# Attention scores as one float32 product per head group instead of three rounded-part products

## The chip, the cores and the metric

The kernel runs on one core of one Trainium2 chip. Its time is the device time of one execution in microseconds (us), taken as the median of several runs. TensorE (PE in the rows) multiplies, VectorE (DVE), ScalarE (ACT) and GpSimd (POOL) do the elementwise work, SyncE (SP) issues most loads and stores. Each engine works through its own list of instructions in order and waits on semaphores, which are counters that other engines raise.

## What is computed

A block of cross attention followed by a mixture of experts, 32 batches of 128 rows with 128 features, all float32. With 16 heads of 8 features:

```python
q = layernorm(x) @ Wq.T + bq;  k = ctx @ Wk.T + bk;  v = ctx @ Wv.T + bv
atten = einsum('bqhd,bkhd->bhqk', q, k) / sqrt(8)          # per batch and head 128 x 128
atten = softmax(where(causal mask, -1e10, atten))
x = x + tanh(g_xattn) * (einsum('bhqk,bkhv->bqhv', atten, v) @ Wo.T + bo)
# then: layernorm, router over 8 experts, the best two of them per row,
# gelu(x @ up[e].T) @ down[e].T weighted and added, times tanh(g_ffn), added to x
```

## The kernel before

The work has four stages, one after the other on TensorE.

**Projections.** The 32 batches are taken in 8 chunks of 4 (`NC`, `CH`; 512 columns, `CW`). For a chunk, TensorE (`projections`) makes the values V (line 993, four products), the keys (line 995) and the queries (line 998), each of the last two a float32 product with 512 moving columns, and then transposes the context (line 980) and the normalised rows (line 986) of the next chunk. ScalarE (`queries_keys`) takes the keys and the queries out of PSUM into `KT` and `QT` and copies the two transposes into SBUF (lines 501 and 509). VectorE (`chunk_step`) makes the statistics of the next chunk (lines 640 to 648), the normalised rows (652 to 657) and, last, takes V out of PSUM (line 663). TensorE starts a chunk's V when the copied context (line 501) is there and the V and keys of the chunk before were taken out (lines 991, 1002, 1003).

`KT` and `QT` have two halves. The key is written twice: rounded to float32r into half `LEAD`, and in full into half `REST` (lines 517 and 518; queries lines 522 and 523). GpSimd (`split`, line 406) then subtracts the first from the second, so that `REST` holds what rounding left out.

**Attention.** Per batch, GpSimd (`spread`) copies the two parts of the queries (`Qx`, line 388) and lays out four masked copies of the two parts of the keys (`Kx`, line 389); VectorE does so for batch 0 (lines 865, 866). TensorE (`scores`) handles two head groups `pair = (g, g + 1)` at a time, each of four heads, each in a PSUM bank of its own and in 32 rows of the array of its own: eight small bfloat16 products put the causal mask into the two banks (line 1035), then six float32r products, 32 rows by 128 columns with 512 moving columns, add the scores (line 1040): lead x lead, rest x lead and lead x rest, the two groups in turn. There are 64 such pairs, two for each batch. VectorE takes the maxima (line 695), ScalarE the exponentials (line 544), TensorE transposes the probabilities (line 1050), ScalarE copies them (line 567), and TensorE multiplies them with V and with ones (`times_values`, line 1062: four tiles of 32 columns, side by side). A `step` on TensorE does the scores of batch i, the rest of the attention of batch i - 1 and the output product and routing of batch i - 2 (lines 1070, 1077, 1079). The order of each engine is written out by hand.

**Expert weights and routing**, and then the **experts**: blocks of 384 rows through lines 1180 and 1189. The experts reuse the buffers `Kx` and `Qx` for parts of their weights, and the `REST` halves of `QT` and `KT` for the transposed weights (`upT`, `downT`), after the attention.

Of the kernel before, what the change touches and what calls it, by code (L numbers as in the profile page):

```python
# [24 lines left out]
F32R = mybir.dt.float32r  # L25
# [3 lines left out]
ALU = mybir.AluOpType  # L29
ACT = mybir.ActivationFunctionType  # L30
AX = mybir.AxisListType

P = 128
# [6 lines left out]
NC = NB // CH  # L40
CW = CH * P
HG = 4
# [27 lines left out]
QSCALE = float(HD) ** -0.5  # L70
# [31 lines left out]
def flamingo_block(nc, x, ctx_in, g_xattn, g_ffn, wq, bq, wk, bk, wv, bv, wo, bo, rw, rb, up, down, rec, halves, out):  # L102
    ctx = ExitStack()
    with ctx:
# [3 lines left out]
        def sem(name):  # L108
            return ctx.enter_context(nc.semaphore(name))
# [8 lines left out]
        QT = sb("QT", [P, 2, NB * P])  # L118
        KT = sb("KT", [P, 2, NB * P])
        LEAD, REST = 0, 1  # L120
# [16 lines left out]
        Kx = sb("Kx", [P, 2, 2, HG, P], F32R)  # L137
        Qx = sb("Qx", [P, 2, 2, NG, P], F32R)

        AHEAD = 4  # L140
        up_parts = [x[:, p].rearrange("p a n k -> p a (n k)") for x in (Kx, Qx) for p in range(2)]
# [9 lines left out]
        nth_mask = sb("nth_mask", [P, HG])  # L151
        tri8 = sb("tri8", [P, NE, NE])
        b_col = sb("b_col", [P, 2])
        bq_s = sb("bq_s", [P, 1])
# [54 lines left out]
        warm_y = warm_all[:, 3:3 + PARTS]  # L209
        mask_ok = sem("mask_ok"); rest_ok = sem("rest_ok")  # L210

# [122 lines left out]
        def _(pool):  # L334
# [49 lines left out]
            def spread(b, p, used):  # L384

                if used is not None:
                    pool.wait_ge(s_ps, used)
                nc.gpsimd.tensor_copy(Qx[:, p, :, 0], QT[:, :, bass.ds(b * P, P)])  # L388
                nc.gpsimd.tensor_tensor(Kx[:, p], KT[:, :, bass.ds(b * P, P)].unsqueeze(2).to_broadcast([P, 2, HG, P]),  # L389
                                        nth_mask[:].unsqueeze(1).unsqueeze(3).to_broadcast([P, 2, HG, P]),  # L390
                                        ALU.mult).then_inc(kx_ok, 1)

            def own_columns(b, slot, done):

                if done is not None:
                    pool.wait_ge(pv_ps, done)
                nc.gpsimd.tensor_copy(own[1 + slot], V[:, bass.ds(b, 1), :].rearrange("p b (g j e) -> p (b g) j e", g=NG, j=HG)
                                      ).then_inc(slot_ok, 1)

            def split(c):  # L400

                at = bass.ds(c * CW, CW)
                for t, ok, ready in ((KT, k_ok, c + 1), (QT, q_ok, c + 2)):
                    pool.wait_ge(ok, ready)
                    pool.sem_inc(pool_went, 1)
                    nc.gpsimd.tensor_tensor(t[:, REST, at].bitcast(F32R), t[:, REST, at], t[:, LEAD, at],
                                            ALU.subtract).then_inc(rest_ok, 1)


# [33 lines left out]

            split(0)
            with pool.Fori(1, NC - 1) as c:
                split(c)
            pool.wait_ge(q_ps, NC - 1)
# [6 lines left out]
            spread(1, 1, None)  # L454
            split(NC - 1)
            pool.wait_ge(rest_ok, 2 * NC)
            pool.wait_ge(v_ok, NC)
# [37 lines left out]
        def _(act):  # L495
# [15 lines left out]
            def queries_keys(c, p, ahead):  # L511

                if ahead:
                    deviation(c + 1, 1 - p)
                at = bass.ds(c * CW, CW)
                act.wait_ge(k_ps, c + 1)
                nc.scalar.activation(KT[:, LEAD, at].bitcast(F32R), bank[3][:], ACT.Identity, bias=b_col[:, 1:2])
                nc.scalar.activation(KT[:, REST, at], bank[3][:], ACT.Identity, bias=b_col[:, 1:2]).then_inc(k_ok, 1)
                if ahead:
                    context_copy(c + 1, 1 - p)  # L520
                act.wait_ge(q_ps, c + 1)
                nc.scalar.activation(QT[:, LEAD, at].bitcast(F32R), bank[2][:], ACT.Identity, bias=bq_s[:, 0:1], scale=QSCALE)
                nc.scalar.activation(QT[:, REST, at], bank[2][:], ACT.Identity, bias=bq_s[:, 0:1],
                                     scale=QSCALE).then_inc(q_ok, 1)
                if ahead:
                    normalised_copy(c + 1, 1 - p)
# [107 lines left out]
        def _(dve):  # L634
# [222 lines left out]
            def steps(q, turn, placed, sent_chunks):  # L857
                for j in range(1, CH + 1):
# [3 lines left out]
            dve.wait_ge(q_ok, 2)  # L862
            dve.wait_ge(rest_ok, 2)
            dve.wait_ge(mask_ok, 1)
            nc.vector.tensor_copy(Qx[:, 0, :, 0], QT[:, :, 0:P])
            nc.vector.tensor_tensor(Kx[:, 0], KT[:, :, 0:P].unsqueeze(2).to_broadcast([P, 2, HG, P]),
                                    nth_mask[:].unsqueeze(1).unsqueeze(3).to_broadcast([P, 2, HG, P]),
                                    ALU.mult).then_inc(kx_first, 1)
# [94 lines left out]
            for c in range(NC):  # L963
                at = slice(CH * c, CH * c + CH)
# [8 lines left out]
        def _(pe):  # L973
            mm = nc.tensor.matmul
# [47 lines left out]
            def scores(b, p, g, first):  # L1022
# [9 lines left out]
                for r in range(0, P, 32):  # L1032
                    for h, mask in zip(pair, (causal, causal_next)):
                        t = (r + 32 * (h - g)) % P
                        mm(bank[h][r:r + 32, :], ident_b[t:t + 32, t:t + 32], mask[t:t + 32].unsqueeze(1).to_broadcast([32, HG, P]),  # L1035
                           start=True, stop=False, skip_group_check=True)
                for q_part, k_part in ((LEAD, LEAD), (REST, LEAD), (LEAD, REST)):
                    for h in pair:
                        rows = slice(32 * h, 32 * h + 32)
                        m = mm(bank[h][:], Qx[rows, p, q_part, 0], Kx[rows, p, k_part].rearrange("p h k -> p (h k)"),  # L1040
                               start=False, stop=(k_part == REST), skip_group_check=True)
                        if k_part == REST:
                            m.then_inc(s_ps, 1)

# [172 lines left out]
```

## Time and profile before

| | |
|---|---|
| median of 3 runs | 468.97 us (468.71 to 469.57) |
| the profiled execution | 467.67 us |
| its span, first to last instruction | 465.9 us |
| projections, TensorE's V of chunk 0 to the first mask product | 11.8 to 49.4 us |
| attention | 49.4 to about 292 us |
| expert weights, routing | about 292 to 322 us |
| experts and the sum | about 322 to 466 us |

The profile is of one execution. An instruction is named by its line in the kernel, the engine, and what it writes and reads. "PEld" are TensorE's weight loads; TensorE's float32 products show as two records each, float32r and bfloat16 products and transposes as one. What a row tells of idle time stands in brackets: how long the engine had been idle before, and what ended it.

### The profile page before, as it was taken

What the parts mean: (1) busy time and instruction counts of PE and PEld (TensorE: products, weight loads), DVE (VectorE), ACT (ScalarE), POOL (GpSimd) and SP (SyncE); (2) the same over time, 40 slices, a digit from 0 to 9 for tenths busy, and PEclk for the clock granted to TensorE, in tenths of its full rate; (3) what the DMA queues carried; (4) which work ended last, traced back from release to release, by engine and by line L of the source; (5) the groups of instructions that cost most, each with busy time, mean ns of one, the idle gap of its engine ahead of it and who ended that gap; (6) DMA issues with size and microseconds to landing.
All of it is one profiled execution on the core that took longest, in us unless ns stands there. A gap on an engine that the chain in (4) does not pass through costs nothing.

```text
span 465.9 us, 14997 instructions
## 1 busy us (share of the span) xinstructions
PE 416.7 (89%) x4886; PEld 327.4 (70%) x4886; DVE 330.6 (71%) x1136; ACT 308.7 (66%) x890; POOL 260.4 (56%) x318
## 2 busy tenths in 40 slices
PE   2988699999999999999999998657999999999940
PEld 2655367676676767676666766556999999999940
DVE  3888547678889888898898997673556565454547
ACT  1677789999998989998989988271433343344310
POOL 5346934434268477485683945773555655555550
PEclk9999799999999999999999999676999999999985
DMA  4338400000000000000000100123433323322299
GB/s 130 118 109 244 164 1 3 2 4 1 3 20 32 0 25 25 13 24 12 18 30 0 37 16 32 56 70 79 116 95 109 93 77 99 104 81 76 75 304 290
DMA packets 43142, 32.46 MB, mean 70 GB/s; under 512 B 4465, under 2 KB 38770, under 8 KB 43106
## 3 DMA queue, kind: packets, MB, share of 16 engines
q1 hardware_dynamic: 34306, 20.20, 15.8%
q0 software_dynamic: 4576, 9.71, 6.0%
q10 hardware_dynamic: 4224, 2.10, 1.5%
q8 instruction: 19, 0.31, 0.3%
q14 instruction: 17, 0.14, 0.1%
HBM read 18.50 MB, written 13.50 MB: 69 GB/s over the span
## 4 chain that ended last, share of the span: by engine, by line
PE 77%; DVE 10%; issue 4%; ACT 4%; DMA 3%; POOL 1%; DVEq 0%; SPq 0%; ACTq 0%; POOLq 0%
PE bank L1062 14%; PE bank L1189 13%; PE bank L1050 12%; PE bank L1040 11%; PE bank L1180 11%; PE bank L1035 4%; PE bank L1165 2%; PE bank L1077 2%; PE bank L1070 1%; ACT probs L544 1%; DMA halves<-probs,ids 1%; DVE rows_sb L657 1%; DMA KT<-halves 1%; DVE x_all L966 1%; PE bank L1079 1%
## 5 line engine op out<-in xcount | busy, mean ns | idle before, releaser
L544 ACT ACTIVATE probs<-bank,nmax 128x128 f32<-128x128 f32 x512 | 144.5, 401 | 17.6 <-DVE nmax L695 17.6
L488 POOL DMA_INDIRECT halves<-probs,ids x75 | 73.1, 975 | 61.5 <-DVE probs L958 42.9
L625 ACT ACTIVATE rows_sb<-bank 128x384 f32<-128x384 f32 x100 | 49.2, 492 | 84.8 <-PE bank L1180 82.3
L695 DVE TENSOR_REDUCE nmax<-bank 128x4 f32<-128x512 f32 x128 | 82.8, 685 | 30.1 <-PE bank L1040 29.4
L423 POOL DMA_INDIRECT records<-record,places x64 | 63.1, 986 | 47.0 <-DVE places L822 31.1
L567 ACT COPY probsT<-bank 128x512 f32<-128x512 f32 x128 | 76.6, 628 | 5.3 <-PE bank L1050 4.1
L1189 PE MATMUL bank<-KT,rows_sb 128*128 128x128 f32 x600 | 71.1, 275 | 0.0
L1050 PE MATMUL bank<-ident,probs 128*128 128x128 f32 x512 | 70.8, 282 | 0.0
L1189 PEld LDWEIGHTS bank<-KT,rows_sb 128*128 128x128 f32 x600 | 69.0, 192 | 0.0
L1050 PEld LDWEIGHTS bank<-ident,probs 128*128 128x128 f32 x512 | 55.6, 142 | 18.2 <-issue 16.8
L1040 PE MATMUL bank<-Kx,Qx 32*128 32x512 f32 x384 | 62.5, 429 | 0.0
L389 POOL TENSOR_TENSOR Kx<-KT,nth_mask 128x1024 fp32r<-128x1024 f32 x31 | 58.7, 1894 | 0.0
L1062 PE MATMUL bank<-probsT,columns 128*32 128x128 f32 x1024 | 54.0, 283 | 1.0 <-ACT probsT L567 0.9
L1062 PE MATMUL bank<-probsT,ones_slot 128*32 128x128 f32 x1024 | 51.7, 274 | 0.0
L388 POOL CAST Qx<-QT 128x256 fp32r (+1 forms) x31 | 12.5, 403 | 61.1 <-PE bank L1040 61.0
L1040 PEld LDWEIGHTS bank<-Kx,Qx 32*128 32x128 f32 x384 | 31.3, 185 | 17.7 <-issue 14.7
L1062 PEld LDWEIGHTS bank<-probsT,columns 128*32 128x32 f32 x1024 | 21.1, 108 | 21.4 <-ACT probsT L567 9.8
L1180 PE MATMUL bank<-blkT,Qx 128*128 128x384 f32 x168 | 33.0, 344 | 0.0
L1062 PEld LDWEIGHTS bank<-probsT,ones_slot 128*32 128x32 f32 x1024 | 30.8, 111 | 0.0
L700 DVE RECIPROCAL rden<-bank 128x128 f32<-128x128 f32 x32 | 30.3, 946 | 0.0
L1035 PE MATMUL bank<-causal,ident_b 32*32 32x512 bf16 x256 | 26.1, 388 | 3.9 <-issue 2.0
L1180 PEld LDWEIGHTS bank<-blkT,Qx 128*128 128x128 f32 x168 | 28.9, 188 | 0.0
(171 smaller groups left out, 651.5 us busy)
## 6 DMA issues: line engine op xcount, KB each, us to landing
w_raw<-records SPq DMA_DIRECT2D x26, 207.0 KB
x_all<-in_x SPq DMA_DIRECT2D x8, 256.0 KB, 2.9
rows_sb<-in_ctx SPq DMA_DIRECT2D x8, 256.0 KB, 3.2
down_raw<-in_L_ffn_expert_down SPq DMA_DIRECT2D x1, 2048.0 KB, 15.3
QT<-halves SPq DMA_DIRECT2D x8, 256.0 KB, 5.3
KT<-halves SPq DMA_DIRECT2D x8, 256.0 KB, 4.3
out<-x_all ACTq DMA_DIRECT2D x8, 256.0 KB, 4.0
records<-pad_rec SPq DMA_DIRECT2D x8, 207.0 KB, 3.0
```

The lines of the kernel that those rows point to most:

```text
L389: nc.gpsimd.tensor_tensor(Kx[:, p], KT[:, :, bass.ds(b * P, P)].unsqueeze(2).to_broadcast([P, 2, HG, P]), nth_mask[:].unsqueeze(1).unsquee ...
L423: nc.gpsimd.indirect_dma_start(rec[:, :], bass.IndirectOffsetOnAxis(places[:, turn, k, j:j + 1].bitcast(U32), 0), record[:, turn, j, :], N ...
L488: nc.gpsimd.indirect_dma_start(halves[:, :], bass.IndirectOffsetOnAxis(ids[:, part:part + 1].bitcast(U32), 0), y[:, part, :], None).then_i ...
L544: e = nc.scalar.activation(probs[:, p, h], bank[g][:, (h - HG * g) * P:(h - HG * g + 1) * P], ACT.Exp, bias=nmax[:, p, h:h + 1])
L567: nc.scalar.copy(probsT[:, g % 2], bank[4 + g % 2][:]).then_inc(pT_ok[g % 2], 1)
L625: nc.scalar.activation(hidden[:, c], bank[c][:, 0:TRIO], ACT.Gelu).then_inc(gelu_ok, 1)
L695: nc.vector.tensor_reduce(nmax[:, p, HG * g:HG * g + HG], bank[g][:].rearrange("p (h k) -> p h k", h=HG), AX.X, ALU.max, negate=True).then ...
L1040: m = mm(bank[h][:], Qx[rows, p, q_part, 0], Kx[rows, p, k_part].rearrange("p h k -> p (h k)"), start=False, stop=(k_part == REST), skip_g ...
L1050: m = nc.tensor.transpose(bank[4 + g % 2][:, j * P:(j + 1) * P], probs[:, p, HG * g + j], ident[:])
L1062: m = mm(bank[6][32 * j:32 * j + 32, at:at + P], values[:, c:c + 32], probsT[:, g % 2, j * P:(j + 1) * P], start=(g == 0 and at == 0), sto ...
L1180: m = mm(bank[c][:, 0:TRIO], up_parts[e % AHEAD][:, w_part, c * P:(c + 1) * P], blkT[:, r_part], start=(w_part == r_part), stop=(r_part == ...
L1189: m = mm(down_bank[part][:, 0:P], hidden[:, c, part * P:(part + 1) * P], downT[:, FC * e + c], start=(c == 0), stop=(c == FC - 1))
```

## The change

The scores of a head group become one float32 product in the same 32 rows of the array and the same bank, in place of three float32r products. The keys and queries are written once, unrounded, so ScalarE's second writes (lines 518 and 523) and GpSimd's subtractions (`split`, line 406) go. `spread` copies one part of the queries (128 columns in place of 256) and lays out one part of the keys (512 columns in place of 1024), in full float32, into space in the `REST` halves; VectorE's first of these likewise. The masks, the maxima, the exponentials and everything behind them are the same, and so is the order of the groups.

```diff
+        Kf = KT[:, REST, 0:2 * HG * P].rearrange("p (a h k) -> p a h k", a=2, h=HG)
+        Qf = QT[:, REST, 0:2 * P].rearrange("p (a k) -> p a k", a=2)
...
-                nc.gpsimd.tensor_copy(Qx[:, p, :, 0], QT[:, :, bass.ds(b * P, P)])
-                nc.gpsimd.tensor_tensor(Kx[:, p], KT[:, :, bass.ds(b * P, P)].unsqueeze(2).to_broadcast([P, 2, HG, P]),
-                                        nth_mask[:].unsqueeze(1).unsqueeze(3).to_broadcast([P, 2, HG, P]),
-                                        ALU.mult).then_inc(kx_ok, 1)
+                at = bass.ds(b * P, P)
+                nc.gpsimd.tensor_copy(Qf[:, p], QT[:, LEAD, at])
+                nc.gpsimd.tensor_tensor(Kf[:, p], KT[:, LEAD, at].unsqueeze(1).to_broadcast([P, HG, P]),
+                                        nth_mask[:].unsqueeze(2).to_broadcast([P, HG, P]), ALU.mult).then_inc(kx_ok, 1)
...
-            split(0)
-            with pool.Fori(1, NC - 1) as c:
-                split(c)
...
-            split(NC - 1)
-            pool.wait_ge(rest_ok, 2 * NC)
+            pool.wait_ge(k_ok, NC)
+            pool.wait_ge(q_ok, NC + 1)
...
-                nc.scalar.activation(KT[:, LEAD, at].bitcast(F32R), bank[3][:], ACT.Identity, bias=b_col[:, 1:2])
-                nc.scalar.activation(KT[:, REST, at], bank[3][:], ACT.Identity, bias=b_col[:, 1:2]).then_inc(k_ok, 1)
+                nc.scalar.activation(KT[:, LEAD, at], bank[3][:], ACT.Identity, bias=b_col[:, 1:2]).then_inc(k_ok, 1)
...
-                nc.scalar.activation(QT[:, LEAD, at].bitcast(F32R), bank[2][:], ACT.Identity, bias=bq_s[:, 0:1], scale=QSCALE)
-                nc.scalar.activation(QT[:, REST, at], bank[2][:], ACT.Identity, bias=bq_s[:, 0:1],
+                nc.scalar.activation(QT[:, LEAD, at], bank[2][:], ACT.Identity, bias=bq_s[:, 0:1],
                                      scale=QSCALE).then_inc(q_ok, 1)
...
-                for q_part, k_part in ((LEAD, LEAD), (REST, LEAD), (LEAD, REST)):
-                    for h in pair:
-                        rows = slice(32 * h, 32 * h + 32)
-                        m = mm(bank[h][:], Qx[rows, p, q_part, 0], Kx[rows, p, k_part].rearrange("p h k -> p (h k)"),
-                               start=False, stop=(k_part == REST), skip_group_check=True)
-                        if k_part == REST:
-                            m.then_inc(s_ps, 1)
+                for h in pair:
+                    rows = slice(32 * h, 32 * h + 32)
+                    mm(bank[h][:], Qf[rows, p], Kf[rows, p].rearrange("p h k -> p (h k)"),
+                       start=False, stop=True, skip_group_check=True).then_inc(s_ps, 1)
```

On TensorE, this stands at the end of a pair's masks and behind it (`bank` is PSUM), before the change:

```order
L1035 MATMUL bank<-causal,ident_b 32x512
L1035 MATMUL bank<-causal_next,ident_b 32x512
L1040 MATMUL bank<-Kx,Qx 128x512 x6
L1050 MATMUL bank<-ident,probs 128x128 x8
L1062 MATMUL bank<-probsT,columns 32x128 x4
```

and now, with the same neighbours:

```order
L1021 MATMUL bank<-causal,ident_b 32x512
L1021 MATMUL bank<-causal_next,ident_b 32x512
L1025 MATMUL bank<-KT,QT 128x512 x2
L1033 MATMUL bank<-ident,probs 128x128 x8
L1045 MATMUL bank<-probsT,columns 32x128 x4
```

Six instructions in one place became two; nothing else moved. On ScalarE, the last two chunks of the projections and what follows them (`columns` holds the copied transposes, `sd` the deviations) read before:

```order
L505 ACTIVATE sd<-mv 128x4
L517 ACTIVATE KT<-bank,b_col 128x512
L518 ACTIVATE KT<-bank,b_col 128x512
L501 COPY columns<-bank 128x512
L522 ACTIVATE QT<-bank,bq_s 128x512
L523 ACTIVATE QT<-bank,bq_s 128x512
L509 COPY columns<-bank 128x512
L517 ACTIVATE KT<-bank,b_col 128x512
L518 ACTIVATE KT<-bank,b_col 128x512
L522 ACTIVATE QT<-bank,bq_s 128x512
L523 ACTIVATE QT<-bank,bq_s 128x512
L537 ACT_TABLE_LOAD
```

and now:

```order
L494 ACTIVATE sd<-mv 128x4
L506 ACTIVATE KT<-bank,b_col 128x512
L490 COPY columns<-bank 128x512
L510 ACTIVATE QT<-bank,bq_s 128x512
L498 COPY columns<-bank 128x512
L506 ACTIVATE KT<-bank,b_col 128x512
L510 ACTIVATE QT<-bank,bq_s 128x512
L524 ACT_TABLE_LOAD
```

Each chunk has one write of the keys and one of the queries where it had two, so the copy of the context (line 501, now 490) stands directly behind the keys.

## Rows read from the trace of the kernel before

**Rows 1.** The page: shares of the chain that ended last, by engine.
```profile
PE 77%; DVE 10%; issue 4%; ACT 4%; DMA 3%; POOL 1%; DVEq 0%; SPq 0%; ACTq 0%; POOLq 0%
```

**Rows 2.** Stretches: busy us of each engine, granted clock, DMA; attention, then projections.
```profile
60.00:290.00 230.00, 228.06 (x3534) 157.24 (x3533) 192.67 (x627) 208.43 (x683) 130.16 (x163) 1.00 0.04 15
16.00:50.00 34.00, 27.92 (x151) 17.50 (x151) 28.48 (x110) 27.27 (x52) 20.85 (x18) 1.00 0.61 184
```

**Rows 3.** Waits: who waited for what, us in total, times, longest.
```profile
PEld bank L1062 <- ACT probsT L567: 9.8, 27, 0.6
PEld bank L1062 <- issue: 9.0, 42, 0.4
```

**Rows 4.** Groups of instructions, of the page: the score products (busy us, mean ns).
```profile
L1040 PE MATMUL bank<-Kx,Qx 32*128 32x512 f32 x384 | 62.5, 429 | 0.0
```

**Rows 5.** Timeline of TensorE, one score pair in short windows: start, duration, what.
```profile
121.81 0.50 PE L1040 MATMUL bank<-Kx,Qx 32*128 32x512 f32 x2
...
122.15 0.64 PE L1040 MATMUL bank<-Kx,Qx 32*128 32x512 f32 x4
...
122.38 0.41 PE L1040 MATMUL bank<-Kx,Qx 32*128 32x512 f32 x2
122.72 0.33 PE L1050 MATMUL bank<-ident,probs 128*128 128x128 f32 x1
```

**Rows 6.** Timeline of TensorE: one chunk of the projections.
```profile
26.30 1.16 PE L993 MATMUL bank<-wT,columns 128*128 128x128 f32 x8
...
27.30 1.02 PE L995 MATMUL bank<-columns,wT 128*128 128x512 f32 x2
...
28.16 1.02 PE L998 MATMUL bank<-columns,wT 128*128 128x512 f32 x2
...
29.02 0.60 PE L980 MATMUL bank<-ident,rows_sb 128*128 128x128 f32 x4
```

**Rows 7.** Timeline of TensorE: four float32 column tiles side by side.
```profile
120.25 0.40 PE L1062 MATMUL bank<-probsT,ones_slot 128*32 128x128 f32 x8
...
120.47 0.40 PE L1062 MATMUL bank<-probsT,columns 128*32 128x128 f32 x8
```

**Rows 8.** Timeline: VectorE's line 648 beside GpSimd's line 406.
```profile
27.33 1.26 POOL L406 TENSOR_TENSOR QT<-QT  x1 [0.36 <-ACT QT L523]
...
27.49 1.13 DVE L648 TENSOR_SCALAR mv<-mv 128x4 f32<-128x4 f32 x1
```

**Rows 9.** Line 648 over the run: ns min/median/max, first and last start.
```profile
L648 DVE TENSOR_SCALAR mv<-mv x8: 169/1042/1164, 4.9 to 41.2; 128x4 f32<-128x4 f32 x8
```

**Rows 10.** Timeline: one round of VectorE in the projections, V out to V out.
```profile
25.57 0.68 DVE L663 TENSOR_TENSOR V<-bank,b_row 128x512 f32 x1
...
30.34 0.68 DVE L663 TENSOR_TENSOR V<-bank,b_row 128x512 f32 x1
```

**Rows 11.** Timeline: the context copy, V of chunk 1 behind it, V of chunk 7.
```profile
16.50 0.59 ACT L501 COPY columns<-bank 128x512 f32<-128x512 f32 x1
...
17.23 1.13 PE L993 MATMUL bank<-wT,columns 128*128 128x128 f32 x8 [0.33 <-ACT columns L501]
...
44.76 1.16 PE L993 MATMUL bank<-wT,columns 128*128 128x128 f32 x8
```

**Rows 12.** Timeline: last queries to the first scores.
```profile
46.62 1.02 PE L998 MATMUL bank<-columns,wT 128*128 128x512 f32 x2
...
48.54 0.70 ACT L523 ACTIVATE QT<-bank,bq_s 128x512 f32<-128x512 f32 x1
...
49.45 0.37 PE L1035 MATMUL bank<-causal,ident_b 32*32 32x512 bf16 x1 [1.81 <-ACT QT L523]
```

**Rows 13.** Chain that ended last, in order of time: before batch 1's scores.
```profile
51.98 2.02 issue
54.00 0.63 PE bank L1035 x8
```

**Rows 14.** Stretches as in rows 2: the granted clock at the start of the attention.
```profile
52.00:54.00 2.00, 0.00 (x1) 0.03 (x1) 1.48 (x3) 2.00 (x10) 1.94 (x3) 0.59 0.01 5
54.00:56.00 2.00, 2.00 (x14) 0.94 (x14) 0.00 (x0) 1.97 (x8) 1.94 (x4) 0.50 0.04 8
...
58.00:60.00 2.00, 2.00 (x25) 1.50 (x24) 0.00 (x0) 1.86 (x7) 0.13 (x1) 0.71 0.00 0
```

More of the change, by code:

```diff
@@ L209, in flamingo_block @@
         warm_y = warm_all[:, 3:3 + PARTS]
-        mask_ok = sem("mask_ok"); rest_ok = sem("rest_ok")
+        mask_ok = sem("mask_ok")
         bank = [ctx.enter_context(nc.psum_tensor(f"bank{i}", [P, 512], F32)) for i in range(8)]
@@ L398, in own_columns @@
                                       ).then_inc(slot_ok, 1)
[L400 to L407, printed above, removed]
             pool.wait_ge(w_in, 64)
@@ L862, in _ @@
             dve.wait_ge(q_ok, 2)
-            dve.wait_ge(rest_ok, 2)
             dve.wait_ge(mask_ok, 1)
-            nc.vector.tensor_copy(Qx[:, 0, :, 0], QT[:, :, 0:P])
-            nc.vector.tensor_tensor(Kx[:, 0], KT[:, :, 0:P].unsqueeze(2).to_broadcast([P, 2, HG, P]),
-                                    nth_mask[:].unsqueeze(1).unsqueeze(3).to_broadcast([P, 2, HG, P]),
+            nc.vector.tensor_copy(Qf[:, 0], QT[:, LEAD, 0:P])
+            nc.vector.tensor_tensor(Kf[:, 0], KT[:, LEAD, 0:P].unsqueeze(1).to_broadcast([P, HG, P]),
+                                    nth_mask[:].unsqueeze(2).to_broadcast([P, HG, P]),
                                     ALU.mult).then_inc(kx_first, 1)
```

## The prediction

> **What bounds the kernel now.** I read the chain that ended last first: 77% of it is TensorE [rows 1]. The stretches by stage then tell two regimes apart. In the attention TensorE's products are busy 228.06 of 230 us, at a granted clock of 1.00, with ScalarE next at 208.43 and VectorE at 192.67 [rows 2]: there TensorE sets the pace and what is added to it is paid. In the projections no engine is full: of 34 us TensorE is busy 27.92, VectorE 28.48, ScalarE 27.27 [rows 2]. They wait for each other in a round, and what is taken from the right engine there comes back. The change does one thing in each stage, with opposite signs.
>
> **Attention: the score products.** There are 384 products, six for each of 64 pairs [rows 4]. In one pair the two groups' products start together, the first two at 121.81, the next two at 122.15, the last two at 122.38, and the transposes at 122.72 [rows 5]. So a pass of a float32r product with 512 columns takes 0.23 us for both groups; the first has 0.11 us more ahead of it (0.34 - 0.23), for its weights, and behind the last lie 0.34 - 0.23 = 0.11 us until the next work starts. Sum 0.11 + 3 x 0.23 + 0.11 = 0.91 us.
>
> A float32 product with 512 columns stands in the projections: keys at 27.30, queries at 28.16, next work at 29.02 [rows 6], 0.86 us each, in two records of 0.43. No row shows a float32 product in 32 rows of the array. Whether two run side by side I read from the nearest rows: float32r products in just these row tiles do [rows 5], and float32 products in four column tiles do: their eight records take 0.22 us (120.25 to 120.47) [rows 7], while eight records of the same 128 columns in the full array take 1.00 us (26.30 to 27.30) [rows 6]. So I take a pair as 0.11 + 0.86 + 0.11 = 1.08 us, 0.17 more than before; with the rounding of four starts I use 0.18. The bounds are 0.17 and, if each record loses as much to its start as a float32r pass could (one more 0.01 to 0.03 each), 0.24.
>
> Page "FP8 and Floating Point Precision" of the Trainium skill, section TensorE Precision Notes, counts a true float32 product as four passes through the array. Were each as long as a float32r pass here, an estimate from the page would be 4 x 0.23 = 0.92 in place of 0.86 us, 0.06 us more for each of 62 pairs and 3.7 us more in all, a time of 478.7 us against 475.0. The trace differs from that estimate so far: its float32 product takes 0.86 us [rows 6].
>
> Of the 64 pairs the two of batch 0 cost nothing: behind them TensorE waits 2.02 us for that batch's maxima and exponentials [rows 13]. The other 62 pay: 62 x 0.18 = 11.2 us. The first of them runs at a granted clock of 0.50 [rows 14], so twice: +0.2. Together **+11.4 us**.
>
> Something of it falls into TensorE's own waits. The weight loads of line 1062 wait 9.8 us in 27 cases for the copied probabilities, 0.36 each, where the ordinary gap is 9.0 / 42 = 0.21 [rows 3]; the excess, 0.15 x 27 = 4.0 us, is the most that later scores could swallow, and nothing the least. But the products themselves leave only 230 - 228.06 = 1.9 us idle [rows 2], so I take **-1.5 us**. ScalarE, 21.6 us free of 230 [rows 2], and VectorE get more time per batch and don't take over. GpSimd's spreading is halved, but GpSimd is busy 130.16 of 230 us [rows 2] and starts it more than a step ahead: that gives nothing.
>
> **Projections: ScalarE's second writes and GpSimd's subtractions.** The subtraction on GpSimd runs from 27.33 to 28.59, and a VectorE operation on 128x4 elements that starts inside it, at 27.49, ends with it, at 28.62 [rows 8]; its fastest takes 0.17 us, its median 1.04 [rows 9]. That is 0.96 us lost of VectorE's round, which is 4.77 us from V to V (25.57 to 30.34) [rows 10] and would be 3.81 without. What is late next is TensorE with the context copy: V at 26.30, keys, queries, and the transposes done at 29.62, without a stop [rows 6]; 0.04 us to the copy, which now has only one write of the keys ahead of it; the copy, 0.59 us; and 0.14 us from its end (17.09) to V (17.23) [rows 11]. That makes 3.32 + 0.04 + 0.59 + 0.14 = 4.09 us, over VectorE's 3.81. Now six rounds, from V of chunk 1 at 17.23 to V of chunk 7 at 44.76 [rows 11], take 4.59 each. So 6 x 0.50 = **-3.0 us**. Bounds: nothing, if TensorE's waits there hang on something else, and 6 x 0.78 = -4.7 if VectorE's round set the pace.
>
> At the end of the stage the last queries leave TensorE at 47.64 (46.62 + 1.02), ScalarE's fourth write ends at 49.24 and the first mask product follows at 49.45, after 1.81 us of idle [rows 12]. With one write each, the keys' is done before the queries are there, and 0.05 + 0.70 + 0.21 = 0.96 us are left: **-0.8 us** (bounds: nothing, and -1.3, if both of the queries' writes had been in the way entirely). The table load, the gate and batch 0's maxima follow ScalarE's last write as before and move with it.
>
> **Sum.** 11.4 - 1.5 - 3.0 - 0.8 = +6.1 us. On the profiled execution's 467.67 us that gives 473.8; the median shown, 468.97, is 1.3 us above that execution, so the median would be 475.1, and I say **475.0 us**. A difference under 0.2%, 0.9 us, a measurement of this kernel can hardly tell from none.
>
> **The rivals.**
>
> The clock doesn't fall at the start of the attention. The granted clock is 0.50 from about 52.4 on and until about 59.2 (0.71 on the mean of 58 to 60) [rows 14]; from 54.00 on TensorE works in it [rows 13], 5.2 us, which would take 2.6 at full clock. For it: the idle time ahead of the scores shrinks from 1.81 to 0.96 us, and that behind batch 0's scores by 0.36. Against it: both idle stretches remain. 472.4 us. The opposite, a further such stretch elsewhere as everything shifts, gives 477.6.
>
> The float32 products of a pair overlap only in part. If the second group's first record starts only with the first group's second, the pair takes three records, 0.43 us more: 62 x 0.43 = 26.7, 501.7 us. If they run one behind the other altogether, four records, 53.3 more: 528.3 us. For it: no row has float32 in row tiles. Against it: rows 5 and 7 as above.
>
> The attention's pace isn't TensorE's (the other side). If the chain from scores over maxima and exponentials back to the transposes sets it and TensorE only looks full, because the ends of its products are modelled, its extra 0.37 us per batch would vanish in idle time; all of it, and the time is 468.97 - 3.8 = 465.2. It decides from the point where 0.25 us per batch are swallowed, two thirds. For it: ScalarE's 208.43 us are near. Against it: 1.9 us of idle in 230 is 0.06 per batch [rows 2].
>
> The float32 product in a row tile costs only one record's time, 0.43 us, its two records in different parts of the array. A pair would take 0.65 us, 0.26 less than now, 16 us in all, within ScalarE's free 21.6: about 449 us. Nothing but the small tile speaks for it; in the column tiles both records take their 0.11 us [rows 7].
>
> **How the numbers follow.** Chances: the sum as worked out 0.70; the clock stays up 0.12; part or no overlap 0.05 and 0.04; TensorE not the pace 0.06; the cheap product 0.03. The likeliest case's own range: the pair at 0.24 adds 3.7 and a further slow stretch of the clock 2.6, not both in full; a pair at 0.17, all 4.0 us of waits swallowed and -4.7 in the projections take off 4.8. That makes 470.5 to 480, which holds the second case too, and leaves out the others, 0.18. Faster by over 0.2% are the last two cases, 0.09; within 0.2% a mixture of them with the first, 0.02; slower 0.89.
>
> **What would show it.** In the changed kernel's trace two float32 products of a pair start together and the next work starts about 1.08 us after the first; line 648 takes 0.17 us throughout; six rounds of V take about 4.1 us each; the first mask follows the last queries by about a microsecond; TensorE's busy time in the attention grows by some 10 us and stays near all of it, while ScalarE's share falls. The prediction is wrong if pairs take 1.5 us or 0.65, if TensorE gets gaps in the attention, or if the rounds stay at 4.6.

## The result and the profile after

The changed kernel takes 473.5 us, the median of four runs (471.17 to 474.19), beside 469.27 (468.71 to 469.71) of the kernel before: a ratio of 1.0082 [1.0051, 1.0114], so it is slower, by 0.8% (the square brackets hold a 95% interval). The profiled execution takes 471.17 us, its span 469.3. Timed again later, beside the experiments, it took 474.16 (472.85 to 475.46, five runs), ratio 1.0113 [1.0088, 1.0137].

The page of the changed kernel shows the chain by engine (beside [rows 1]), the score products (beside [rows 4]) and GpSimd's spreading of the keys:

```profile
PE 83%; DVE 5%; DMA 3%; issue 3%; ACT 2%; POOL 1%; SPq 1%; POOLq 0%; DVEq 0%; ACTq 0%
...
L1025 PE MATMUL bank<-KT,QT 32*128 32x512 f32 x256 | 72.1, 640 | 0.0
...
L392 POOL TENSOR_TENSOR KT<-KT,nth_mask 128x512 f32<-128x512 f32 x31 | 32.2, 1039 | 0.0
```

VectorE's share of the chain is halved, and TensorE took it over. The 128 float32 products show as 256 records.

Stretches of the attention and of the projections (columns as in [rows 2]):

```profile
56.00:286.00 230.00, 229.71 (x3301) 142.07 (x3295) 184.00 (x610) 202.74 (x664) 96.69 (x158) 1.00 0.04 14
15.00:45.00 30.00, 27.03 (x152) 17.66 (x150) 22.00 (x113) 18.75 (x37) 2.25 (x5) 1.00 0.61 178
```

In the attention TensorE is busy 229.71 of 230 us, where it was 228.06, and ScalarE, VectorE and GpSimd all have less to do per microsecond. In the projections TensorE is now busy 27.03 of 30 us, where it was 27.92 of 34, and nobody else is near it.

One pair of scores on TensorE's timeline (beside [rows 5]):

```profile
117.64 0.39 PE L1021 MATMUL bank<-causal_next,ident_b 32*32 32x512 bf16 x1
117.96 1.13 PE L1025 MATMUL bank<-KT,QT 32*128 32x512 f32 x4
119.02 1.09 PE L1033 MATMUL bank<-ident,probs 128*128 128x128 f32 x8
```

From the first score product to the next work it is 1.06 us for two products, which is what one of them would take (two records of 0.43 and the change to the next work). Over the 58 pairs from the fourth batch on the mean is 1.058 us (1.057 to 1.059); before it was 0.896 (0.890 to 0.906).

Of the first stretch of the run, the chain in order of time shows one round of the projections and the way into the attention (start, duration, what; beside [rows 11 to 13]):

```profile
16.71 1.13 PE bank L979 x8
...
20.03 0.59 ACT columns L490
20.67 1.16 PE bank L979 x8
21.83 0.86 PE bank L981 x2
22.69 0.86 PE bank L984 x2
23.55 0.45 PE bank L966 x4
24.02 0.60 ACT columns L490
24.62 0.14 issue
24.75 1.13 PE bank L979 x8
...
40.84 1.13 PE bank L979 x8
...
42.83 0.87 PE bank L984 x2
43.72 0.70 ACT QT L510
45.03 1.06 PE bank L1025 x4
...
46.42 1.06 PE bank L1025 x4
47.48 1.68 issue
...
49.56 1.06 PE bank L1025 x4
```

From V of chunk 1 (16.71) to V of chunk 7 (40.84) six rounds take 24.13 us, 4.02 each, where they took 4.59 [rows 11]. A round is V, keys, queries, the context's transposes, and ScalarE's copy; VectorE isn't in it any more. The queries are written once (43.72), and then the first mask follows:

```profile
44.62 0.37 PE L1021 MATMUL bank<-causal,ident_b 32*32 32x512 bf16 x1 [0.94 <-ACT QT L510]
```

Its wait is 0.94 us, where it was 1.81 [rows 12]. VectorE's small operation that was held up before (line 648 then, line 635 now; the group of the line over the run, beside [rows 9]):

```profile
L635 DVE TENSOR_SCALAR mv<-mv x8: 169/169/252, 5.0 to 37.2; 128x4 f32<-128x4 f32 x8
```

The clock at the start of the attention did not fall in this execution; in the profiled one of the later timing it did. The two stand here as stretches, first the execution at 471.17 us, then the one at 475.46 (beside [rows 14]):

```profile
48.00:50.00 2.00, 0.84 (x10) 0.44 (x12) 0.80 (x2) 2.00 (x10) 1.62 (x3) 1.00 0.40 150
50.00:52.00 2.00, 1.76 (x16) 0.97 (x16) 1.29 (x2) 1.88 (x7) 0.00 (x0) 1.00 0.03 8
```

```profile
48.00:50.00 2.00, 0.43 (x3) 0.00 (x0) 1.68 (x3) 2.00 (x9) 1.37 (x3) 0.98 0.83 305
50.00:52.00 2.00, 1.90 (x12) 0.65 (x12) 0.00 (x0) 2.00 (x9) 0.56 (x2) 0.50 0.05 13
...
56.00:58.00 2.00, 2.00 (x32) 1.47 (x30) 0.00 (x0) 1.90 (x8) 0.00 (x0) 0.81 0.01 4
```

The last column but two is the granted clock; in the later execution it is 0.50 from about 49.9 to 56.7 us. Here the pieces of the time stand side by side, each read from the timeline by the first instructions of two places (us):

| piece | before | after, 471.17 | after, 475.46 |
|---|---|---|---|
| first instruction to V of chunk 1 | 17.23 | 16.71 | 17.66 |
| V of chunk 1 to V of chunk 7 | 27.53 | 24.13 | 24.13 |
| V of chunk 7 to the first mask | 4.69 | 3.78 | 3.78 |
| first mask to batch 1's first mask | 4.55 | 4.54 | 4.53 |
| from there to batch 2's | 8.94 | 7.31 | 10.03 |
| from there to the last pair's masks | 220.42 | 229.07 | 229.09 |
| last pair to the last of the experts' products | 164.71 | 164.74 | 165.14 |
| from there to the end | 17.82 | 19.00 | 19.33 |

The change's own pieces repeat to hundredths of a microsecond: -3.40 and -0.91 in the projections, +8.66 in the attention. The first row, the clock in the fifth and the last two rows differ from execution to execution (in the experiments the first was 16.5 to 17.9 us and the last 17.6 to 19.3), and together they are as large as the change's effect.

### The profile page after: what moved, and what is told of

It is laid out like the page before. It is cut to its first block, busy times and chain, and to the rows that moved or that the text cites. A ratio compares the mean times of both kernels' runs of the same rounds, so it can differ in the third digit from the quotient of the medians.

```text
span 469.3 us, 14643 instructions
## 1 busy us (share of the span) xinstructions
PE 421.5 (90%) x4758; PEld 313.8 (67%) x4758; DVE 321.8 (69%) x1136; ACT 299.9 (64%) x874; POOL 208.0 (44%) x302
## 4 chain that ended last, share of the span: by engine, by line
PE 83%; DVE 5%; DMA 3%; issue 3%; ACT 2%; POOL 1%; SPq 1%; POOLq 0%; DVEq 0%; ACTq 0%
PE bank L1045 14%; PE bank L1025 14%; PE bank L1172 13%; PE bank L1033 12%; PE bank L1163 11%; PE bank L1021 5%; PE bank L979 2%; PE bank L1060 2%; PE bank L1148 2%; DMA halves<-probs,ids 2%; PE bank L1053 2%; PE bank L981 2%; PE bank L984 1%; DMA KT<-halves 1%; ACT columns L490 1%
## 5 line engine op out<-in xcount | busy, mean ns | idle before, releaser
L1025 PE MATMUL bank<-KT,QT 32*128 32x512 f32 x256 | 72.1, 640 | 0.0
L391 POOL COPY QT<-QT 128x128 f32 (+1 forms) x31 | 9.2, 295 | 96.5 <-PE bank L1025 93.5
L1045 PEld LDWEIGHTS bank<-probsT,columns 128*32 128x32 f32 x1024 | 22.8, 108 | 31.9 <-ACT probsT L554 20.7
L392 POOL TENSOR_TENSOR KT<-KT,nth_mask 128x512 f32<-128x512 f32 x31 | 32.2, 1039 | 0.0
L1025 PEld LDWEIGHTS bank<-KT,QT 32*128 32x128 f32 x256 | 19.1, 182 | 14.5 <-issue 14.5
L1163 PE MATMUL bank<-blkT,Kx 128*128 128x384 f32 x132 | 27.5, 360 | 1.4 <-DVE blkT L924 1.4
```

Source lines behind the costliest of these rows:

```text
L392: nc.gpsimd.tensor_tensor(Kf[:, p], KT[:, LEAD, at].unsqueeze(1).to_broadcast([P, HG, P]), nth_mask[:].unsqueeze(2).to_broadcast([P, HG, P ...
L1025: mm(bank[h][:], Qf[rows, p], Kf[rows, p].rearrange("p h k -> p (h k)"), start=False, stop=True, skip_group_check=True).then_inc(s_ps, 1)
L1045: m = mm(bank[6][32 * j:32 * j + 32, at:at + P], values[:, c:c + 32], probsT[:, g % 2, j * P:(j + 1) * P], start=(g == 0 and at == 0), sto ...
L1163: m = mm(bank[c][:, 0:TRIO], up_parts[e % AHEAD][:, w_part, c * P:(c + 1) * P], blkT[:, r_part], start=(w_part == r_part), stop=(r_part == ...
```

## Experiments

The theory: in the attention TensorE's own time for a pair decides, and the float32 products of a pair run side by side; in the projections GpSimd's subtractions hold VectorE up, and ScalarE's second writes delay the first mask. "Rounds" are the time from V to V, over six.

**Products alone.** The changed kernel with the second writes and the subtractions put back, both into space that nobody reads.

```diff
-                nc.scalar.activation(KT[:, LEAD, at], bank[3][:], ACT.Identity, bias=b_col[:, 1:2]).then_inc(k_ok, 1)
+                nc.scalar.activation(KT[:, LEAD, at], bank[3][:], ACT.Identity, bias=b_col[:, 1:2])
+                nc.scalar.activation(twice[:, 0], bank[3][:], ACT.Identity, bias=b_col[:, 1:2]).then_inc(k_ok, 1)
...
+                    nc.gpsimd.tensor_tensor(unused[:, n], t[:, LEAD, at], t[:, LEAD, at],
+                                            ALU.subtract).then_inc(rest_ok, 1)
```

> The changed kernel with both burdens of the projections put back: ScalarE writes keys and queries a second time (to a place nobody reads) and GpSimd subtracts per chunk (its result isn't read either). Theory A (the float32 products cost 8 to 10 us in the attention, the projections gave back 4.8): first mask product at about 49.4 us as in the kernel before, time 478.3 us (477 to 480). Rival (the attention cost less and the projections gave less): no more than 475.

Measured: 475.53 us (474.92 to 477.28), ratio 1.0154 [1.0128, 1.018]. The attention's piece is the changed kernel's. But the time is under the range expected, because the rounds are 4.29 us and not 4.59. The timeline shows why:

```profile
25.77 1.04 POOL L412 TENSOR_TENSOR record<-KT 128x512 f32 x1 [1.91 <-ACT probs L523]
...
26.87 0.17 DVE L653 TENSOR_SCALAR mv<-mv 128x4 f32<-128x4 f32 x1
...
27.37 1.04 POOL L412 TENSOR_TENSOR record<-QT 128x512 f32 x1 [0.56 <-ACT probs L528]
...
27.72 0.18 DVE L657 RECIPROCAL rstd<-sd 128x4 f32<-128x4 f32 x1 [0.68 <-ACT sd L510]
...
27.93 0.50 DVE L659 SCALAR_TENSOR_TENSOR nmr<-mv,rstd 128x4 f32<-128x4 f32 x1
```

VectorE's addition of epsilon falls between the two subtractions and takes 0.17 us; a later operation meets the second one and is held to its end, 0.50 in place of 0.16 us. Over the projections VectorE loses 1.8 us to the subtractions here, before 5.7. So the hold is not a fixed price of a subtraction: it depends on where the two meet. The subtractions take 1.04 us here, where they took 1.26 [rows 8].

**Second writes alone** put back.

```diff
+                nc.scalar.activation(twice[:, 0], bank[3][:], ACT.Identity, bias=b_col[:, 1:2]).then_inc(k_ok, 1)
...
+                nc.scalar.activation(twice[:, 1], bank[2][:], ACT.Identity, bias=bq_s[:, 0:1],
```

> The changed kernel with only ScalarE's second writes put back (nobody reads them). Theory A (GpSimd's subtractions, by holding up VectorE, were what cost the projections; the second writes cost only 0.1 us per round and 0.9 behind the last queries): 1.5 us over the changed kernel, 475.0 us, rounds of about 4.1 us. Rival (ScalarE's writes were what cost): rounds of 4.5 us, 477.5 to 478.5.

Measured: 473.25 us (473.04 to 476.06), ratio 1.0103 [1.0079, 1.0127], not to be told from the changed kernel's 1.0113. In the trace the rounds are 4.13 us, and V of chunk 7 to the first mask is 4.68 us, together 1.6 us more than in the changed kernel. The median doesn't show them. Four of the seven executions have a mean granted clock of 0.965 to 0.967, like the one execution of the changed kernel that kept its clock up (0.966), so the clock may have hidden them; that isn't shown, as only the slowest execution, at 0.957, was profiled.

**Subtractions alone** put back.

```diff
+            split(0)
+            with pool.Fori(1, NC - 1) as c:
+                split(c)
```

> The changed kernel with only GpSimd's subtractions put back (results not read). Theory A: VectorE's line of 128x4 elements takes about 1 us again, rounds of 4.4 to 4.6 us, 2.5 to 3.5 us over the changed kernel, 476 to 477 us. Rival (the subtractions lay beside other work): rounds of 4.0 to 4.1, 473.5 us.

Measured: 475.39 us (473.81 to 476.17), ratio 1.0141 [1.0115, 1.0167]. Rounds of 4.26 us, last piece 3.79. Both kinds of round stand in this one trace; here the held one:

```profile
26.46 1.04 POOL L411 TENSOR_TENSOR record<-QT 128x512 f32 x1 [0.56 <-ACT QT L525]
...
26.53 0.99 DVE L650 TENSOR_SCALAR mv<-mv 128x4 f32<-128x4 f32 x1
...
28.21 1.83 DVE L659 TENSOR_SCALAR rows_sb<-x_all,rstd,nmr 128x128 f32 x4
```

VectorE starts 0.07 us behind GpSimd and ends with it, at 27.52. Late by this, the normalised rows run into the next subtraction, from 28.91 on, and take 1.83 us in place of 1.11. This one round takes 5.40 us and makes the whole difference: the other five take 3.96 and 4.08 us in turn, as in the changed kernel, and line 650 takes 0.17 us in them. The four kernels by piece:

| | rounds | V of chunk 7 to first mask | V of chunk 1 to first mask |
|---|---|---|---|
| before | 4.59 | 4.69 | 32.22 |
| products alone | 4.29 | 4.69 | 30.42 |
| with second writes | 4.13 | 4.68 | 29.49 |
| with subtractions | 4.26 | 3.79 | 29.35 |
| after | 4.02 | 3.78 | 27.91 |

The end of the stage belongs to the second writes, 0.90 us, with or without subtractions. On the mean of six rounds the subtractions alone cost 0.24 us, all of it in one round of this execution, the writes alone 0.11 and both together 0.27; in the kernel before they cost 0.57.

**The length of the subtraction.** Products alone once more, with the subtraction's output in float32r, as it was before, to see whether its length (1.26 against 1.04 us) decides.

```diff
-                    nc.gpsimd.tensor_tensor(unused[:, n], t[:, LEAD, at], t[:, LEAD, at],
+                    nc.gpsimd.tensor_tensor(unused[:, n].bitcast(F32R), t[:, LEAD, at], t[:, LEAD, at],
```

> As the earlier run with the second writes and the subtractions put back, but GpSimd writes its (unread) result as float32r, as in the kernel before: its subtraction took 1.04 us with a float32 result and 1.27 in the kernel before. Theory A: 1.27 us again, VectorE loses 4 to 6 us to it between the first chunk and the last, rounds of 4.5 to 4.6 us, 3.5 to 5 us over the changed kernel. Rival (what VectorE loses hangs on the place where the two meet, not on the subtraction's length): rounds stay at 4.3 us, 3 us over it.

Measured: 476.42 us (475.79 to 478.82), ratio 1.0194 [1.0162, 1.0225], with rounds of 4.29 and a subtraction of 1.04 us as before the edit. So the output's type doesn't make the length, and the experiment didn't produce the longer subtraction that it was to try. Both kernels read the same half twice and write elsewhere, the kernel before reads both halves and writes into one of them; whether that makes the 0.22 us stays open.

**The kernel before without the held operation.** Epsilon becomes the bias of ScalarE's square root, and the rows are normalised from mean and deviation, without the product of the two; the subtractions stay as they were.

```diff
-                nc.vector.tensor_scalar(mv[:, p, :, 1], mv[:, p, :, 1], EPS, None, ALU.add).then_inc(mv_ok, 1)
+                s.then_inc(mv_ok, 1)
...
-                nc.scalar.activation(sd[:, p], mv[:, p, :, 1], ACT.Sqrt).then_inc(sd_ok, 1)
+                nc.scalar.activation(sd[:, p], mv[:, p, :, 1], ACT.Sqrt, bias=eps_c[:, 0:1]).then_inc(sd_ok, 1)
```

> The kernel before, with its three products, second writes and subtractions, but without the two small VectorE operations that GpSimd's subtraction held up: the epsilon goes in as the bias of ScalarE's square root, and the normalised row is (x - mean) * rstd in one operation of two steps, so the product of mean and rstd is not needed. Theory A (those two operations were what made the rounds 4.6 us): rounds of 4.1 to 4.2 us, 2.5 to 3.5 us under the kernel before, about 465 us. Rival (another operation is held up in their place): rounds over 4.4 us, no change that can be told.

Measured: 467.62 us (466.08 to 468.24, twelve runs) beside 468.27, ratio 0.9984 [0.9968, 1.0]: a gain at the edge of what can be told. The rounds fell from 4.59 to 4.24 us, six times 0.35. The subtraction, still of full length, now holds the next operation:

```profile
26.62 1.26 POOL L406 TENSOR_TENSOR QT<-QT  x1 [0.37 <-ACT QT L523]
...
27.28 1.45 DVE L653 TENSOR_SCALAR rows_sb<-x_all,mv,rstd 128x128 f32 x4
```

The four normalised rows take 1.45 us, where they take 1.11 unheld; the trace has six such holds of about 0.35, 2.1 us in all. So the rival's mechanism is real, at about a third of the size (2.1 us of holds where the kernel before has 5.7). In this execution the half clock began at 48.2 us and lasted longer, 10.2 us against 6.8; the first mask to batch 1's took 4.99 us, 0.44 more than before, and batch 1's step 9.58, 0.64 more. That took back 1.1 of the 2.1 us.

**The changed kernel without those operations**, the same edit.

> The changed kernel with the two VectorE operations for each chunk of the statistics left out that the chip can do elsewhere (epsilon as a bias of ScalarE's square root, the normalised rows from mean and deviation directly). The theory says that in the changed kernel the rounds of the projections are TensorE's (with the context copy), no longer VectorE's: rounds stay at 4.0 us, and the time is that of the changed kernel within 0.5 us. The rival, that VectorE's own round still sets them, expects rounds of 3.6 to 3.8 us and a time some 1.5 to 2.5 us shorter.

Measured: 473.84 us (472.53 to 475.27), ratio 1.0124 [1.0091, 1.0158] beside 1.0113 of the changed kernel on the same chip, rounds 4.02 us as there. VectorE doesn't set the rounds of the changed kernel.

**Both groups in the same 32 rows.** The second group's scores are computed from the first group's heads, so what this kernel returns is not what the others return.

```diff
-                    rows = slice(32 * h, 32 * h + 32)
+                    rows = slice(32 * g, 32 * g + 32)
```

> The changed kernel with both groups of a pair in the same 32 rows of the array (the second group so gets the first group's queries and keys: its scores are wrong). Theory A (in the changed kernel the two float32 products run side by side, each 0.86 us): they now run one behind the other, a pair takes 1.92 us in place of 1.06, 62 x 0.86 = 53 us more, 525 us. Rival (they already shared something, and each runs faster alone): a pair of 1.5 us or less, under 500 us.

Measured: 522.37 us, one run, and a pair on TensorE's timeline is:

```profile
119.97 1.98 PE L1025 MATMUL bank<-KT,QT 32*128 32x512 f32 x4
121.88 0.33 PE L1033 MATMUL bank<-ident,probs 128*128 128x128 f32 x1
```

1.91 us in place of 1.06: 0.85 more, two records of 0.43, for each pair. A batch takes 9.34 us in place of 7.64. So it is the two row tiles that let two float32 products cost the time of one.

**Three products, rest parts made late.** The other way to be rid of the work in the projections: keep the three float32r products, and let GpSimd make both parts of a batch's keys and queries where it spreads them, in the attention.

```diff
+                nc.gpsimd.tensor_copy(K2[:, p, LEAD].bitcast(F32R), KT[:, LEAD, at]).then_inc(lead_ok, 1)
...
+                nc.gpsimd.tensor_tensor(K2[:, p, REST].bitcast(F32R), KT[:, LEAD, at], K2[:, p, LEAD],
+                                        ALU.subtract).then_inc(part_ok, 1)
```

> Three rounded-part products as before, keys and queries written once in float32, and the parts made per batch inside spread on GpSimd, four more operations of 128x128 a batch (batch 0's on VectorE). Theory A: attention as in the kernel before (0.89 us a pair), projections as in the changed one (4.0 us a round): 473.5 - 8.6 to 473.5 - 9.5, so about 464.5 us (463.5 to 466), faster than both. Rival (GpSimd becomes late and TensorE waits for the spread keys): over 468 us, with idle time of TensorE ahead of the masks.

Measured: 479.55 us (477.7 to 480.79), ratio 1.0229 [1.02, 1.0257]. The expectation missed by 15 us. The projections did as expected (rounds 4.02 us, first mask at 45.27), and most batches take the 7.3 us of the kernel before. But ten batches from batch 13 on, in which VectorE also routes, take 8.7 to 9.8 (a stretch of 6.8 us at half clock, at 158 us, lies among the first of them). In such a batch:

```profile
203.97 1.89 POOL L399 TENSOR_TENSOR Kx<-KT,nth_mask 128x1024 fp32r<-128x1024 f32 x1
```

```profile
204.17 0.18 DVE L771 RECIPROCAL lmax<-lsum 128x4 f32<-128x4 f32 x1
204.38 1.54 DVE L772 TENSOR_TENSOR rprob<-rprob,lmax 128x32 f32<-128x32 f32 x1
```

```profile
208.63 1.14 ACT L539 ACTIVATE probs<-bank,nmax 128x128 f32<-128x128 f32 x4 [1.96 <-DVE nmax L690]
```

VectorE's two-input operation on 32 columns starts inside GpSimd's spreading and ends 0.06 us behind it, after 1.54 us; the routing is late, the maxima stand behind it on VectorE, and ScalarE waits 1.96 us for them. Such holds fall on several lines: from batch 2's first mask to the last pair's, VectorE's operations that run over the shortest of their kind by more than 0.06 us do so by 19.8 us in all, each of them while a GpSimd operation runs, where it is 4.3 us in the kernel before; the difference, 15.5 us, is near the 16.0 us by which that stretch grew (236.43 in place of 220.42). Of the chain 21% is now VectorE's, and 62% TensorE's. The rival's number held, not its place: TensorE waits behind VectorE and ScalarE, not for keys.

**TensorE kept at work.** The changed kernel with 7 transposes ahead of the first mask and 14 between batch 0's and batch 1's scores, which nobody reads.

```diff
+            for k in range(7):
+                nc.tensor.transpose(bank[7][:, (k % 4) * P:(k % 4 + 1) * P], wT[:, 3], ident[:])
```

> The changed kernel with 7 transposes that nobody reads on TensorE ahead of the first mask product and 14 between the scores of batch 0 and those of batch 1, in time in which TensorE would idle. If the granted clock at half speed at the start of the attention comes from that idle time: no stretch at half clock there, 5 to 6 us less at half clock in most executions, 2 us under the changed kernel, times of 471 us or less. Rival (the clock falls there whatever TensorE does): the time and the clock of the changed kernel, within 0.5 us.

Measured: 471.6 us (471.02 to 473.28), ratio 1.0077 [1.0049, 1.0105]. The first mask isn't later for it (3.75 us behind V of chunk 7), and batch 1's step is 7.31 us. The stretch around it has the full clock:

```profile
50.00:54.00 4.00, 3.73 (x42) 2.10 (x41) 1.29 (x2) 3.87 (x14) 0.76 (x3) 1.00 0.06 18
```

So the fall of the clock at the start of the attention costs the changed kernel 2.7 us by batch 1's step (10.03 to 7.31), and some 1.7 us by the ratios (1.0113 to 1.0077, taken on two chips), whose intervals overlap.

**The changed kernel again,** on the same chip as the next one.

> The changed kernel once more, beside the kernel with fillers and on the same chip. The theory, that the one execution at 471.2 us differs from those at 473.2 to 474.2 by whether the granted clock falls at the start of the attention, expects two groups of times, some 2 to 2.6 us apart, and in each execution the sum of TensorE's time at the half clock some 5 to 7 us shorter in the fast group. The rival, that the spread has nothing to do with the clock, expects no such link.

Measured: 474.16 us (472.85 to 475.46). Two groups didn't appear: the mean granted clock of these five executions is 0.960 to 0.963, and that of the four in the first timing 0.966 (at 471.17 us), 0.963, 0.962 and 0.960; a fifth there that the median leaves out has 0.961. So one in ten executions kept the clock up, as far as the mean tells. Why that one did is open. That this execution was 4.3 us under the one at 475.46 is to 2.7 us batch 1's step and to 1.0 the first row of the table above.

**A version under both.** The kernel before, without the held operations and with the transposes.

```diff
+                s.then_inc(mv_ok, 1)
...
+            busy(14)
```

> The kernel before with the same values computed, with epsilon added as the bias of ScalarE's square root, without VectorE's product of mean and deviation (the normalised rows are made from mean and deviation directly), and with TensorE kept at work at the start of the attention by 7 transposes that nobody reads ahead of the first mask product and 14 between batch 0's and batch 1's scores. The theory: the shorter rounds (4.24 us in the kernel without the fillers) and the full granted clock at the start are worth their sum, because they lie in different stages; batch 1's step, which took 9.58 us without the fillers, takes 7.2 to 7.3, and the time is 2 to 2.6 us under the 467.6 of that kernel: 465 to 465.6 us, under both kernels. The rival: the fall of the clock only comes later, in batches that are just as full; then a step of a later batch takes about 10 us and the time stays at 467 to 468.

Measured: 466.05 us (464.76 to 467.45, eleven runs) beside 468.74, ratio 0.9947 [0.993, 0.9965]. That is faster than the kernel before and the changed one, half a microsecond above the range expected. Rounds are 4.24 us, batch 1's step 6.97, and the clock stays up (first without the transposes, then with them):

```profile
50.00:54.00 4.00, 2.44 (x16) 0.98 (x14) 1.51 (x3) 3.90 (x16) 3.88 (x6) 0.50 0.05 14
```

```profile
50.00:54.00 4.00, 3.02 (x29) 1.93 (x27) 2.15 (x4) 4.00 (x16) 3.88 (x5) 1.00 0.07 25
```

By the ratios the first edit alone gave 0.16%, and the transposes on top of it 0.37% (0.9984 to 0.9947), as much as in the changed kernel (0.36%); these steps, too, lie between runs on two chips.

## Why the prediction held, step by step

The sign and the range held: 475.0 us (470.5 to 480) against 473.5, and 474.16 on the later chip. The sum was too high, by 1.4 us or by 0.7, as one counts the clock. The change's own pieces come to -3.40 - 0.91 - 0.02 + 8.66, and batch 1's step at full clock from 6.97 to 7.31 (the two kernels with transposes), +0.34; together +4.7 us, where the sum said +6.1. The +0.34 is an estimate, since in the faster of the two batch 0 takes 0.5 us longer (5.08 against 4.57) and batch 1 so begins later. Between the two executions in which the clock fell, at 467.67 and 475.46 us, that step grew by more, from 8.94 to 10.03, because the stretch of half clock lies on 6.6 us of work there (batch 1 starts at 50.1 us) and on 5.2 before [rows 13, 14]; counted that way the pieces come to +5.4.

- **The pair.** Predicted 0.91 to 1.08 us, +0.18; measured 0.896 to 1.058, +0.162. They run side by side, as read from [rows 5, 7], and the run in one tile, which paid 0.85 us more for a pair, shows it. 62 pairs cost 10.0 us, not 11.2: the mis-sized term, of which 0.6 us came from rounding 0.17 up to 0.18. Beside the 0.86 of the two records 0.20 us are lost ahead and behind, not 0.22. Its upper bound, 0.24, was wide.
- **Swallowed in waits.** The attention pays 9.0 us net, against 9.9 predicted, so 1.0 of the 10.0 is swallowed, not 1.5. TensorE's idle time of 1.9 us in 230 fell to 0.3, so little was left to give.
- **TensorE's pace (the rival on the other side).** This rival is out: ScalarE's time in 230 us went down from 208.43 to 202.74, since batches became longer and its work stayed.
- **The projections.** Predicted 4.09 us for a round set by TensorE and the copy, -3.0; measured 4.02, -3.40. The sum of the pieces is right in every second round, 20.67 to 24.75, 4.08; in the others the copy ends only 0.05 us ahead of V, not 0.14, and the round is 3.96. The cause named, VectorE held by GpSimd, is shown by the runs with it put back, but its size is not the 0.96 us a round that was read off one round: with the products alone changed and both kinds of work left in, 0.30 of the 0.57 us a round were gone as well, since VectorE then passes ahead of the subtraction. Why that run fell into the better order, whether by its shorter subtraction or otherwise, isn't settled.
- **The end of the stage.** Predicted -0.8, measured -0.91; it is the second writes'.
- **The clock.** The likeliest case, that it falls at the start, held in nine of ten executions, as far as their mean granted clock tells; the rival at 0.12 came true in one, the profiled one at 471.17 us. The price predicted, 2.6 us, is 2.7 in batch 1's step, partly by luck: it was read off the 5.2 us of work that lay in the kernel before's stretch, and in the changed kernel 6.6 us do. Against the 6.97 us that the step takes at full clock, the fall costs the kernel before 2.0.
- **GpSimd's halved spreading gives nothing.** No run tests it alone. The operation fell from 1.89 to 1.04 us, and with it VectorE's holds in the attention, measured as above, from 4.3 to 0.5 us. Little of that reached TensorE: the twelve batches with routing are slower than the others by 0.23 us on the mean, where it was 0.28, 0.6 us in all.

The Trainium skill's page "FP8 and Floating Point Precision", section TensorE Precision Notes, counts four passes for a float32 product; were each as long as a float32r pass, an estimate from the page and the rows, the pair would take 1.14 us. The traces disagree with that estimate: 1.058 us.

## What to carry to other kernels

Count a change in precision by the records that run one behind another in a row tile, not by its products: here three float32r passes of 0.23 us became two records of 0.43 us, and 10 us in a stage that TensorE fills is more than 4.3 us in one that it doesn't. When one engine holds another up, measure the hold over all rounds, for a small shift in order can undo it or double it; and before giving an idle engine more work, look whom it holds up there. Where one stage ends with TensorE idle, see what the granted clock does next, as there may be two microseconds for some work that nobody reads.

## What the runs showed of the hardware

Float32 products of 512 columns in two tiles of 32 rows run side by side: 1.06 us for two, against 1.91 in one tile.

Some of VectorE's operations end with GpSimd's two-input operation when they start inside it: 0.99 us for an addition on 128x4 elements in place of 0.17, 1.54 for a product on 128x32, and 0.50 for a product on 128x4. A reciprocal on 128x4, at 27.72 inside a subtraction from 27.37 on, took 0.18 and was not held. The Trainium skill's page "SBUF — State Buffer", section Who interferes with whom, says of the two engines' shared ports: "Issue order, not op shape, decides who blocks." The traces agree as to order: with the subtractions alone put back, the addition of epsilon takes 0.17 us at 22.39, ahead of the subtraction of 22.48, and 0.99 at 26.53, behind that of 26.46.

The granted clock fell to 0.50 at the start of the attention in one execution of the changed kernel and stayed at 1.00 in another, though both have the same 4.5 us from the first mask to batch 1's. In the profiled executions of kernels with two row tiles batch 1's step took 8.5 to 10.4 us with a stretch of half clock there, and 7.0 to 7.3 without.

A subtraction on GpSimd took 1.04 us where both operands were the same array and 1.26 to 1.28 where they were two halves of one and the result went into one of them; which of the two makes the difference is open.
